# Another order of the front of an eight-core transformer block

## The chip, the cores and the metric

One Trainium2 chip, all 8 cores, each with one batch element of the block: x of 1024 x 128 floats, and the same weights on each core. The cores exchange nothing. The metric is the device time in microseconds of the slowest core, median over the runs shown.

## The reference, cut to what matters

```python
mod = (silu(c) @ wmod).reshape(8, 6, 1, -1)
sa, ca, ga, sb, cb, gb = (mod[:, i] for i in range(6))
ga = (2 * (ga >= 0) - 1) * maximum(abs(ga), 0.25)      # gb alike
h = layernorm(x) * (1 + ca) + sa
q, k, v = h @ Wq.T + bq, h @ Wk.T + bk, h @ Wv.T + bv
x = x + ga * (softmax(causal(q @ k.T) / sqrt(128)) @ v)
h = layernorm(x) * (1 + cb) + sb
y = square(relu(h @ W_fc.T)) @ W_proj.T
mem, count = 0, 0
for _ in range(5):
    mem = 0.9 * mem + y - (mem > 1)
    count += mem > 1
x = x + gb * count / 5
```

The five steps of the neuron are a function of y alone, so the kernel counts how many of five thresholds y passes.

## The kernel before

The 1024 rows of x are eight tiles of 128 rows; two tiles make a chunk (0 to 3). There are no loops over the data: each engine has its own list of calls, written out by hand in the order in which it runs them, and waits on semaphores where an operand comes from another engine. So every list is a queue in order: what stands behind a waiting call waits too.

The steps, with the names used below:

- Modulation. silu of c is made on ACT (exp) and DVE. PE's `modulation_a` (MODA) gives scale and shift of the first layer norm, `modulation_b` (MODB) those of the second and the two gates. DVE reads both; `gate_diagonals` builds diag_ga and diag_gb.
- Layer norm 1 of chunk c: DVE `statistics1(c)` (two bn_stats, two bn_aggr, one add; it waits for the load of x), POOL `deviation1(c)` (a power; for chunk 0 also the negated mean and a shift), then `normalise1(c)` gives z, on ACT for chunk 0, on DVE for chunks 1 to 3.
- T1(c), PE `t1(c)`: two transposes of z. ACT `key_high_part(c)` reads the bank twice, scaling: key_h in fp32r and key in fp32. POOL `key_low_part(c)` makes key_l, the rest. Every product of scores is made of such high and low parts in three passes (`three`, L306 to L308).
- M and `q_weight`: Wq.T Wk, copied by ACT (`scale_m`), low part by DVE (`m_low_part`). Q(c), PE `query(c)`, needs m and key_l of its chunk. ACT `q_high_part(c)` reads it with the bias column (QBIAS), DVE `q_low_part(c)` makes q_l.
- VALUE, PE `value_weight`: Wv with ga folded in, through diag_ga; ACT `copy_value`. V(c), PE `value_rows(c)`, copied by ACT (chunks 0 and 2) or DVE (1 and 3). ROWS, PE `output_rows`: the bias row and the gate row, copied by ACT (`copy_rows`) and added by POOL (`add_bias_row`).
- Scores of tile t, PE `score(t)` (S0 to S7): needs q_l of its chunk. Tiles 0 to 3 have one PSUM bank each; tiles 4 and up take two banks, 4 those of 0 and 1, 5 those of 2 and 3, 6 those of 4, and 7 those of 5. So S6 waits until `exponential(4)` has read tile 4's scores, S7 for `exponential(5)`. DVE `maximum(t)` then ACT `exponential(t)` give the probabilities with the row sum; DVE `invert_sum(t)`.
- PT(t, h), PE `transpose_probs`, copied by ACT or DVE (`copy_probs`); A(t), PE `attend(t)`; DVE `first_residual(t)`. Then layer norm 2, T2, FC (up), DN (down), the counts and the second residual.
- `split_wfc` on ACT makes the high part of W_fc, which POOL uses much later; `keep_busy(n)` on PE are n filler matmuls of 512 columns, whose result nobody reads.

All PE steps but the scores share a ring of four PSUM banks in the order of the list `WORK_ORDER`: step i takes bank i mod 4, and waits until the reader of step i - 4 is done:

```python
def work_bank(step):
    i = WORK_ORDER.index(step)
    if i >= RING:
        pe.wait_ge(*bank_reader(WORK_ORDER[i - RING]))
    return work[:, i % RING, :]
```

Loads go through SP's queue in this order: x chunk 0, the columns (c, bq, bv), wmod for MODA, x chunk 1, wmod for MODB, x chunks 2 and 3, Wv, W_fc, W_proj. ACT's queue loads Wq and Wk. The change touches none of them.

Of the kernel before, what the change touches and what calls it, by code (L numbers as in the profile page):

```python
# [46 lines left out]
def build(nc, x, columns, w_mod, w_qk, wv, w_fc_t, w_proj_t, out):  # L47
# [42 lines left out]
    def tiles(c):  # L90
        first, n = CHUNKS[c]
        return range(first, first + n)
# [16 lines left out]
    def part_rows(o):  # L109
# [8 lines left out]


    WORK_ORDER = [  # L120
# [16 lines left out]
    with ctx:  # L137
# [163 lines left out]
        def _(pe):  # L301
# [53 lines left out]
            def keep_busy(n):  # L355


                for _ in range(n):
                    mm(scores[:, BLOCKS - 1, :], warm[:, 0:P], warm[:, :], start=True, stop=True)  # L359
# [51 lines left out]
            def t1(c):  # L411

                dst = work_bank(("T1", c))
                pe.wait_ge(const_step, 8)
                pe.wait_ge(z1_ready[c], len(tiles(c)))
                for i, t in enumerate(tiles(c)):
                    last = nc.tensor.transpose(dst[:, i * P:(i + 1) * P], z1[:, t, :], ident[:, :])
                last.then_inc(work_ready, 1)

            def query(c):  # L420
                dst = work_bank(("Q", c))
                pe.wait_ge(m_step, 3)
                pe.wait_ge(key_low[c], 1)
                three(dst[:, 0:width(c)], m_h[:, :], m_l[:, :], key_h[:, cols(c)], key_l[:, cols(c)])\
                    .then_inc(work_ready, 1)
# [26 lines left out]
            def value_rows(c):  # L452

                dst = work_bank(("V", c))
                pe.wait_ge(value_step, 1)
                pe.wait_ge(key_joined[c], 1)
                for i, t in enumerate(tiles(c)):
                    last = mm(dst[:, i * P:(i + 1) * P], key[:, t * P:(t + 1) * P], wv_ga[:, :], start=True, stop=True)  # L458
                last.then_inc(work_ready, 1)
# [48 lines left out]
            keep_busy(2)  # L508
            q_weight()
            modulation_a()  # L510
            keep_busy(5)
            modulation_b()
            keep_busy(3)
            t1(0)
            keep_busy(3)
            q_bias_column()
            keep_busy(2)
            t1(1)
            keep_busy(5)
            value_weight()  # L520
            query(0)
            keep_busy(1)
            t1(2)
            value_rows(0)
            output_rows()
            query(1)
            score(0)
            value_rows(2)
            score(1)
            t1(3)  # L530
            query(2)
            value_rows(1)
            score(2)
            transpose_probs(0, 0)
            value_rows(3)
            score(3)
            attend(0)
            score(4)
            transpose_probs(2, 0)
            transpose_probs(1, 0)  # L540
            query(3)
            score(5)
            transpose_probs(3, 0)
            attend(1)
            score(6)
# [35 lines left out]
        def _(act):  # L581
# [116 lines left out]
            normalise1(0)  # L698
            scale_bq()
            scale_m()  # L700
            widen()
            key_high_part(0)
            copy_q_bias()
            split_wfc()
            key_high_part(1)
            copy_value()
            q_high_part(0)
            key_high_part(2)
            copy_values(0)
            copy_rows()  # L710
            q_high_part(1)
            copy_values(2)
            exponential(0)
            key_high_part(3)
            q_high_part(2)
            exponential(1)
            exponential(2)
            exponential(3)
            copy_probs(1, 0)
            q_high_part(3)  # L720
            exponential(4)
            exponential(5)
            copy_probs(4, 0)
# [25 lines left out]
        def _(dve):  # L749
# [161 lines left out]
            silu_rest()  # L911
            statistics1(1)
            modulation_a()
            statistics1(2)
            normalise1(1)
            modulation_b()
            m_low_part()
            gate_diagonals()
            normalise1(2)
            statistics1(3)  # L920
            q_low_part(0)
            normalise1(3)
            q_low_part(1)
            maximum(0)
            invert_sum(0)
            copy_values(1)
            maximum(1)
            q_low_part(2)
            copy_probs(0, 0)
            copy_values(3)  # L930
            maximum(2)
            maximum(3)
            maximum(4)
            copy_probs(2, 0)
            first_residual(0)
            invert_sum(2)
            q_low_part(3)
            invert_sum(1)
            invert_sum(4)
            maximum(5)  # L940
# [39 lines left out]
        def _(pool):  # L980
# [76 lines left out]
            constants()  # L1057
            deviation1(0)
            deviation1(1)
            deviation1(2)  # L1060
            key_low_part(0)
            key_low_part(1)
            deviation1(3)
            key_low_part(2)
            key_low_part(3)
# [50 lines left out]
```

## Time and profile before

| | us |
|---|---|
| median of 3 runs (lowest, highest) | 59.69 (59.55, 60.35) |
| the profiled execution | 59.81 |
| its spans, cores 0 to 7 | 57.3, 57.4, 57.4, 57.3, 56.9, 57.2, 57.9, 57.0 |
| busy on core 6: PE, DVE, ACT, POOL | 49.5, 43.3, 30.2, 24.9 |
| mean granted TensorE clock, core 6 | 0.976 |

The span runs from the first to the last instruction of a core; the profiled execution's own time is 1.91 us longer than the longest span. All rows are of core 6, the slowest, unless a core is named. Times are counted from the start of the span. In a timeline, a row may merge several instructions of one line (xcount). A duration shown for PE runs until its result has drained, so that the next matmul starts some 0.14 us ahead of the end shown. The bracket at the end of a row is idle time ahead of it and what ended it.

### The profile page before, as it was taken

What the parts mean: (1) busy time and instruction counts of PE and PEld (TensorE: products, weight loads), DVE (VectorE), ACT (ScalarE), POOL (GpSimd) and SP (SyncE); (2) the same over time, 40 slices, a digit from 0 to 9 for tenths busy, and PEclk for the clock granted to TensorE, in tenths of its full rate; (3) what the DMA queues carried; (4) which work ended last, traced back from release to release, by engine and by line L of the source; (5) the groups of instructions that cost most, each with busy time, mean ns of one, the idle gap of its engine ahead of it and who ended that gap; (6) DMA issues with size and microseconds to landing.
All of it is one profiled execution on the core that took longest, in us unless ns stands there. A gap on an engine that the chain in (4) does not pass through costs nothing.

```text
span 57.9 us, 1167 instructions; the slowest of 8 cores (56.9 to 57.9 us)
## 1 busy us (share of the span) xinstructions
PE 49.5 (85%) x375; PEld 43.3 (75%) x376; DVE 43.3 (75%) x143; ACT 30.2 (52%) x70; POOL 24.9 (43%) x48
## 2 busy tenths in 40 slices
PE   4997899989999999999999999999999999930000
PEld 3674566648998798987998989999999999920000
DVE  0007435999766959989899876776999999999940
ACT  1701392848967489269685755059876377000000
POOL 5502540851805400000899453607504069889500
PEclk9999999999999999999999999999999999999955
DMA  0367974000000000000000000000000000022022
GB/s 0 100 146 168 293 216 178 33 0 0 0 11 0 0 0 6 6 0 0 0 0 0 11 0 0 0 0 0 0 0 0 0 0 17 4 88 88 0 91 91
DMA packets 3222, 2.24 MB, mean 39 GB/s; under 512 B 400, under 2 KB 2832, under 8 KB 3216
## 3 DMA queue, kind: packets, MB, share of 16 engines
q1 hardware_dynamic: 3072, 2.03, 13.2%
q10 hardware_dynamic: 144, 0.13, 0.7%
q8 instruction: 3, 0.05, 0.4%
q14 instruction: 3, 0.02, 0.2%
HBM read 1.64 MB, written 0.52 MB: 37 GB/s over the span
## 4 chain that ended last, share of the span: by engine, by line
PE 44%; DVE 32%; DMA 11%; SPq 4%; ACT 3%; issue 2%
PE work L471 14%; DMA x_in<-x 11%; DVE spikes L884 8%; PE work L448 7%; DVE act L891 7%; PE scores L306 4%; PE scores L307 4%; PE scores L308 4%; PE work L458 3%; DVE spikes L880 3%; DVE more_spikes L884 3%; DVE spikes_all L903 2%; DVE more_spikes L880 2%; SPq L274 1%; PE work L479 1%
## 5 line engine op out<-in xcount | busy, mean ns | idle before, releaser
L471 PE MATMUL work<-values,probs_t 128*128 128x128 f32 x72 | 9.0, 277 | 0.0
L471 PEld LDWEIGHTS work<-values,probs_t 128*128 128x128 f32 x72 | 8.4, 192 | 0.1
L503 PE MATMUL work<-wproj_sb,act 128*128 128x128 f32 x64 | 7.8, 275 | 0.0
L1016 POOL TENSOR_TENSOR rstd<-var,minus_half 128x2 f32<-128x2 f32 x4 | 3.2, 810 | 10.1 <-DVE var L808 10.1
L503 PEld LDWEIGHTS work<-wproj_sb,act 128*128 128x128 f32 x64 | 7.5, 191 | 0.0
L652 ACT ACTIVATE probs<-scores,neg_max 128x128 f32<-128x128 f32 (+7 forms) x8 | 5.9, 741 | 2.9 <-DVE neg_max L827 2.9
L801 DVE BATCH_NORM_STATS2 stats<-x_in 128x6 f32<-128x128 f32 x8 | 1.9, 282 | 6.9 <-DMA x_in<-x 6.9
L827 DVE TENSOR_REDUCE neg_max<-scores 128x1 f32<-128x128 f32 (+7 forms) x8 | 5.9, 749 | 0.8 <-PE scores L442 0.8
L359 PE MATMUL scores<-const-bfloat16-1.0 128*128 128x512 bf16 x20 | 5.5, 380 | 0.0
L1028 POOL TENSOR_TENSOR h_l<-h,h_h 128x256 fp32r<-128x256 f32 x4 | 2.9, 730 | 5.8 <-ACT h L674 5.8
L680 ACT ACTIVATE relu<-work 128x512 f32<-128x512 f32 x8 | 4.7, 598 | 1.1 <-PE work L308 0.8
L448 PE MATMUL work<-ident,probs 128*128 128x128 f32 x36 | 5.2, 275 | 0.0
L862 DVE TENSOR_SCALAR z<-x,mv,rstd 128x128 f32<-128x128 f32 x8 | 4.3, 577 | 1.0 <-POOL rstd L1016 1.0
L306 PE MATMUL work<-h_h,wfc_h 128*128 128x256 f32 x16 | 4.8, 301 | 0.0
L306 PE MATMUL scores<-key_h,q_h 128*128 128x512 f32 (+2 forms) x12 | 4.7, 390 | 0.0
L353 PE MATMUL scores<-const-bfloat16-1.0 128*128 128x256 bf16 x21 | 4.0, 373 | 0.8 <-PEq L1109 0.8
L1005 POOL TENSOR_TENSOR rstd<-var,minus_half 128x2 f32<-128x2 f32 x4 | 2.8, 702 | 4.1 <-DVE var L808 4.1
L307 PE MATMUL work<-h_h,wfc_l 128*128 128x256 f32 x16 | 4.5, 279 | 0.0
L308 PE MATMUL work<-h_l,wfc_h 128*128 128x256 f32 x16 | 4.5, 278 | 0.0
L659 ACT ACTIVATE probs_t<-work 128x512 f32<-128x512 f32 (+2 forms) x7 | 3.4, 519 | 2.0 <-PE work L448 1.9
L891 DVE TENSOR_TENSOR act<-relu 128x512 f32<-128x512 f32 x6 | 4.1, 720 | 0.5 <-ACT relu L680 0.5
L1022 POOL TENSOR_TENSOR key_l<-key,key_h 128x256 fp32r<-128x256 f32 x4 | 2.9, 734 | 3.0 <-ACT key L633 3.0
(117 smaller groups left out, 125.8 us busy)
## 6 DMA issues: line engine op xcount, KB each, us to landing
x_in<-x SPq DMA_DIRECT2D x4, 128.0 KB, 5.3
wmod_sb<-w_mod SPq DMA_DIRECT2D x1, 256.0 KB, 5.0
wfc_sb<-w_fc_t SPq DMA_DIRECT2D x1, 256.0 KB, 6.2
wproj_sb<-w_proj_t SPq DMA_DIRECT2D x1, 256.0 KB, 6.3
out<-y_out SPq DMA_DIRECT2D x4, 64.0 KB, 1.5
out<-y_out SPq DMA_DIRECT2D x2, 128.0 KB, 1.8
wqk_sb<-w_qk ACTq DMA_DIRECT2D x1, 128.0 KB, 3.7
wmod_sb<-w_mod SPq DMA_DIRECT2D x1, 128.0 KB, 4.0
```

The costliest lines, as they stand in the source:

```text
L306: mm(dst, a_h, b_h, start=start, stop=False)
L307: mm(dst, a_l, b_h, start=False, stop=False)
L308: return mm(dst, a_h, b_l, start=False, stop=stop)
L359: mm(scores[:, BLOCKS - 1, :], warm[:, 0:P], warm[:, :], start=True, stop=True)
L448: last = nc.tensor.transpose(dst[:, (kt % BLOCKS) * P:(kt % BLOCKS + 1) * P], probs[t][:, kt * P:(kt + 1) * P], ident[:, :])
L471: last = mm(dst[:, 0:D], probs_t[t][:, kt, :], values[:, kt, :], start=kt == 0, stop=kt == t)
L503: last = mm(dst[:, i * P:(i + 1) * P], act2[c][:, j, own], wproj_sb[:, j, :], start=j == 0, stop=j == NF - 1)
L652: nc.scalar.activation(probs[t][:, :], score_bank(t)[:, 0:(t + 1) * P], ACT.Exp, bias=neg_max[:, t:t + 1], accum_out=row_sum[:, t:t + 1])\
L680: nc.scalar.activation(relu[c][:, u * n:(u + 1) * n, :].rearrange("p j t -> p (j t)"), src[:, 0:n * width(c)], ACT.Relu).then_inc(relu_rea ...
L827: v.reduce_max(neg_max[:, t:t + 1], score_bank(t)[:, 0:(t + 1) * P], AX.X, negate=True)\
L884: v.scalar_tensor_tensor(count[:, own, :], src, thetas[n], count[:, own, :], ALU.is_gt, ALU.add).then_inc(output_step[o], 1)
L891: v.tensor_tensor(act2[c][:, own, :], relu[c][:, own, :], relu[c][:, own, :], ALU.mult)\
```

## The change

It changes the order of calls in the four lists, and `WORK_ORDER` with them. No call is added or removed but fillers: `keep_busy` goes from 21 matmuls to 12.

- PE: T1(0) ahead of MODB, T1(1) ahead of QBIAS, Q0 ahead of VALUE, Q1, S0 and S1 ahead of T1(2) and the rows; S3 ahead of Q2; S4 and Q3 ahead of V3 and A0, and S5 ahead of PT(1, 0).
- DVE: statistics of chunk 2 behind the modulation and the gates; q_low_part(0) ahead of normalise1(2), q_low_part(2) ahead of maximum(3), q_low_part(3) ahead of copy_values(3).
- ACT: key_high_part(0) ahead of the two broadcasts of `widen`; q_high_part(0) and q_high_part(1) earlier; q_high_part(3) ahead of copy_probs(1, 0); split_wfc from behind copy_q_bias to behind copy_probs(1, 0), ahead of exponential(4).
- POOL: deviation1(2) behind the low parts of keys 0 and 1.

```diff
--- before.py
+++ after.py
@@ -118,9 +118,9 @@
 
 
     WORK_ORDER = [
-        ("M",), ("MODA",), ("MODB",), ("T1", 0), ("QBIAS",), ("T1", 1), ("VALUE",), ("Q", 0), ("T1", 2), ("V", 0),
-        ("ROWS",), ("Q", 1), ("V", 2), ("T1", 3), ("Q", 2), ("V", 1), ("PT", 0, 0), ("V", 3), ("A", 0),
-        ("PT", 2, 0), ("PT", 1, 0), ("Q", 3), ("PT", 3, 0), ("A", 1), ("PT", 4, 1), ("PT", 4, 0), ("PT", 5, 0),
+        ("M",), ("MODA",), ("T1", 0), ("MODB",), ("T1", 1), ("QBIAS",), ("Q", 0), ("VALUE",), ("Q", 1), ("V", 0),
+        ("T1", 2), ("ROWS",), ("V", 1), ("Q", 2), ("T1", 3), ("V", 2), ("PT", 0, 0), ("Q", 3), ("V", 3), ("A", 0),
+        ("PT", 2, 0), ("PT", 1, 0), ("PT", 3, 0), ("A", 1), ("PT", 4, 1), ("PT", 4, 0), ("PT", 5, 0),
         ("PT", 5, 1), ("A", 4), ("A", 5), ("PT", 6, 0), ("PT", 7, 1), ("PT", 7, 0), ("PT", 6, 1), ("T2", 0),
         ("A", 3), ("A", 2), ("T2", 2), ("A", 7), ("A", 6), ("T2", 1), ("FC", 0, 0), ("FC", 0, 1), ("FC", 2, 0),
         ("FC", 2, 1), ("FC", 1, 0), ("DN", 1), ("T2", 3), ("FC", 1, 1), ("DN", 4), ("DN", 0), ("FC", 3, 0),
@@ -508,38 +508,36 @@
             keep_busy(2)
             q_weight()
             modulation_a()
-            keep_busy(5)
+            keep_busy(4)
+            t1(0)
             modulation_b()
-            keep_busy(3)
-            t1(0)
-            keep_busy(3)
+            keep_busy(2)
+            t1(1)
             q_bias_column()
             keep_busy(2)
-            t1(1)
-            keep_busy(5)
+            query(0)
             value_weight()
-            query(0)
-            keep_busy(1)
+            keep_busy(2)
+            query(1)
+            value_rows(0)
+            score(0)
+            score(1)
             t1(2)
-            value_rows(0)
             output_rows()
-            query(1)
-            score(0)
-            value_rows(2)
-            score(1)
-            t1(3)
-            query(2)
             value_rows(1)
             score(2)
+            score(3)
+            query(2)
+            t1(3)
+            value_rows(2)
             transpose_probs(0, 0)
+            score(4)
+            query(3)
             value_rows(3)
-            score(3)
             attend(0)
-            score(4)
             transpose_probs(2, 0)
+            score(5)
             transpose_probs(1, 0)
-            query(3)
-            score(5)
             transpose_probs(3, 0)
             attend(1)
             score(6)
@@ -698,26 +696,26 @@
             normalise1(0)
             scale_bq()
             scale_m()
+            key_high_part(0)
             widen()
-            key_high_part(0)
+            key_high_part(1)
             copy_q_bias()
-            split_wfc()
-            key_high_part(1)
+            q_high_part(0)
             copy_value()
-            q_high_part(0)
+            q_high_part(1)
+            copy_values(0)
             key_high_part(2)
-            copy_values(0)
             copy_rows()
-            q_high_part(1)
+            exponential(0)
+            exponential(1)
+            q_high_part(2)
+            key_high_part(3)
             copy_values(2)
-            exponential(0)
-            key_high_part(3)
-            q_high_part(2)
-            exponential(1)
             exponential(2)
             exponential(3)
+            q_high_part(3)
             copy_probs(1, 0)
-            q_high_part(3)
+            split_wfc()
             exponential(4)
             exponential(5)
             copy_probs(4, 0)
@@ -911,30 +909,30 @@
             silu_rest()
             statistics1(1)
             modulation_a()
-            statistics1(2)
+            m_low_part()
             normalise1(1)
             modulation_b()
-            m_low_part()
             gate_diagonals()
+            statistics1(2)
+            q_low_part(0)
             normalise1(2)
             statistics1(3)
-            q_low_part(0)
+            maximum(0)
+            q_low_part(1)
+            maximum(1)
             normalise1(3)
-            q_low_part(1)
-            maximum(0)
             invert_sum(0)
             copy_values(1)
-            maximum(1)
+            maximum(2)
             q_low_part(2)
+            maximum(3)
             copy_probs(0, 0)
+            maximum(4)
+            q_low_part(3)
             copy_values(3)
-            maximum(2)
-            maximum(3)
-            maximum(4)
             copy_probs(2, 0)
             first_residual(0)
             invert_sum(2)
-            q_low_part(3)
             invert_sum(1)
             invert_sum(4)
             maximum(5)
@@ -1057,9 +1055,9 @@
             constants()
             deviation1(0)
             deviation1(1)
-            deviation1(2)
             key_low_part(0)
             key_low_part(1)
+            deviation1(2)
             deviation1(3)
             key_low_part(2)
             key_low_part(3)
```

## Rows read from the trace of the kernel before

**Rows 1.** List of cores: span and mean granted clock.
```profile
core 0: 57.3 us, clock 0.977
...
core 6: 57.9 us, clock 0.976
```

**Rows 2.** Timeline of DVE on core 0: start us, us, line, xcount.
```profile
8.10 0.49 DVE L801 BATCH_NORM_STATS2 stats<-x_in 128x6 f32<-128x128 f32 x2 [0.56 <-DMA x_in<-x]
```

**Rows 3.** Timeline of PE on core 6, front: start us, us, line, xcount.
```profile
6.53 1.25 PE L359 MATMUL scores<-const-bfloat16-1.0 128*128 128x512 bf16 x5
7.73 1.05 PE L363 MATMUL work<-silu,wmod_sb 128*128 128x1 f32 x8
...
10.96 0.38 PE L417 MATMUL work<-ident,z 128*128 128x128 f32 x2
...
12.66 0.46 PE L399 MATMUL work<-diag_ga,wv_sb 128*128 128x128 f32 x2 [0.24 <-DVE diag_ga L791]
```

**Rows 4.** Windows, core 6: stretch, its us, busy (x) by engine, PEclk.
```profile
12.66:38.00 25.34, 25.30 (x199) 23.04 (x200) 21.12 (x64) 16.28 (x39) 10.10 (x14) 1.00 0.01 2
```

**Rows 5.** Timeline of PE on core 6, middle.
```profile
19.83 0.48 PE L306 MATMUL scores<-key_h,q_h 128*128 128x512 f32 x1
...
21.96 0.40 PE L306 MATMUL scores<-key_h,q_h 128*128 128x512 f32 x1
...
23.08 0.61 PE L448 MATMUL work<-ident,probs 128*128 128x128 f32 x4
...
23.89 0.48 PE L306 MATMUL scores<-key_h,q_h 128*128 128x512 f32 x1
...
26.17 0.48 PE L306 MATMUL scores<-key_h,q_h 128*128 128x512 f32 x1
```

**Rows 6.** Timeline of ACT on core 6, front and middle.
```profile
6.80 0.88 ACT L640 ACTIVATE z<-x_in,shift,rstd 128x128 f32<-128x128 f32 x2 [1.77 <-POOL shift L1011]
...
9.71 0.47 ACT L630 ACTIVATE key_h<-work,scale_ab 128x256 fp32r<-128x256 f32 x1 [1.05 <-PE work L417]
10.08 0.47 ACT L633 ACTIVATE key<-work,scale_ab 128x256 f32<-128x256 f32 x1
...
10.86 0.63 ACT L625 ACTIVATE wfc_h<-wfc_sb 128x512 fp32r<-128x512 f32 x1
...
21.79 0.39 ACT L659 ACTIVATE probs_t<-work 128x256 f32<-128x256 f32 x1 [0.34 <-PE work L448]
...
22.53 0.79 ACT L652 ACTIVATE probs<-scores,neg_max 128x640 f32<-128x640 f32 x1
23.21 0.20 ACT L652 ACTIVATION_READ_ACCUMULATOR probs<-scores,neg_max 128x1 f32 x1
```

**Rows 7.** Timeline of DVE on core 6, front and middle.
```profile
9.32 0.48 DVE L801 BATCH_NORM_STATS2 stats<-x_in 128x6 f32<-128x128 f32 x2 [1.51 <-DMA x_in<-x]
...
10.13 0.60 DVE L817 TENSOR_SCALAR z<-x_in,mv,rstd 128x128 f32<-128x128 f32 x2
...
11.10 0.63 DVE L780 TENSOR_TENSOR gate_size<-gate_size,gate_negated 128x2 f32<-128x2 f32 x1
...
14.16 0.48 DVE L822 SCALAR_TENSOR_TENSOR q_l<-work,q_bias,q_h 128x256 fp32r<-128x256 f32 x1
...
23.52 0.94 DVE L827 TENSOR_REDUCE neg_max<-scores 128x1 f32<-128x768 f32 x1
```

**Rows 8.** Timeline of POOL on core 6, front.
```profile
10.30 0.72 POOL L1005 TENSOR_TENSOR rstd<-var,minus_half 128x2 f32<-128x2 f32 x1 [1.84 <-DVE var L808]
...
12.36 0.74 POOL L1022 TENSOR_TENSOR key_l<-key,key_h 128x256 fp32r<-128x256 f32 x1 [0.65 <-ACT key L633]
```

**Rows 9.** DMA issues: size, us from issue to landing.
```profile
wv_sb<-wv SPq DMA_DIRECT2D x1, 64.0 KB, 6.0
```

**Rows 10.** Windows behind PE's last matmul, core 6.
```profile
51.30:55.70 4.40, 0.00 (x0) 0.00 (x0) 4.28 (x11) 0.00 (x0) 2.95 (x5) 0.94 0.17 52
55.00:57.90 2.90, 0.00 (x0) 0.00 (x0) 0.65 (x2) 0.00 (x0) 0.00 (x0) 0.52 0.29 90
```

## Prediction

> **What bounds the kernel now.** I read the list of cores first [rows 1]. The slowest core, 6, has a span of 57.9 us and a granted clock of 0.976; core 0 needs 57.3 us, and the eight lie between 56.9 and 57.9. Core 6 stands out for one reason: its third pair of x tiles arrives late. Its statistics of chunk 2 begin at 9.32, on core 0 at 8.10 [rows 2]. DVE has to pass that chunk before it forms the gates, so on core 6 the value weight starts at 12.66 after a wait of 0.24 us for diag_ga [rows 3]. On the other cores that wait is hidden behind the filler matmuls.
>
> Then the windows [rows 4]: from the value weight at 12.66 to 38.0 PE is busy for 25.30 of 25.34 us, at clock 1.00. The chain that ended last is PE alone over this stretch; behind it come ACT and then DVE to the end. So up to 38 the date of one PE instruction decides all: what moves "scores of tile 7" (S7, first matmul at 26.17 [rows 5]) moves the end by as much, in both directions, as no idle time is left behind it to take up a delay. I follow S7.
>
> **The front, part by part (core 6; my estimates, from the durations named).** The loads and their queues are not touched. PE issues the same real work in another order and 12 instead of 21 fillers of 512 columns. A filler is 0.24 us (five in 1.20) [rows 3]; those taken away save nothing by themselves, since PE then waits for operands.
>
> 1. T1(0) moves ahead of MODB. z of chunk 0 is ready at about 7.7 (ACT, 6.80 + 0.88 [rows 6], unchanged), so T1(0) goes at 7.8 and takes 0.22. MODB, 1.05 us for its eight instructions less 0.14 of overlap [rows 3], then covers 8.04 to 8.95. Two fillers end at 9.42. This costs MODB 0.3 us against the 7.73 of before, covered by the fillers.
> 2. DVE no longer waits for x chunk 2: m_low goes at 8.3, z of chunk 1 (0.60 for two [rows 7]) from 8.5 to 9.1. T1(1) starts at 9.42 and lands at 9.80; before it started at 10.96 (0.38 long [rows 3]). So the gain here is 1.5 us, and the late x chunk of core 6 (9.3) has lost its say.
> 3. Gates: MODB lands at 9.09, the small operations follow, and gate_size waits as before for POOL (0.63 [rows 7], POOL now being in key_low(0) from 9.2 to 9.96, 0.74 [rows 8]); diag_ga is ready at about 10.7. Q0 ends at 10.8, so VALUE starts at 10.8 where it was 12.66: 1.85 us early. If gate_size were not held, Q0 would hide the difference. The load of the value weight takes 6.0 us to land [rows 9] and is issued at 4.2, behind seven others on SP, so it is there at 10.2; a DMA 0.6 slower would begin to cost.
> 4. ACT after T1(1): key_high and key, twice 0.47 with starts 0.37 apart [rows 6], 9.84 to 10.68; POOL key_low(1) 10.82 to 11.56; Q1 at 11.70, V0 12.06, S0 12.50, S1 12.93, T1(2) 13.36, output rows 13.58 to 14.24.
> 5. Statistics of chunk 2 now stand behind the gates: 0.81 (9.32 to 10.13 [rows 7]), 10.6 to 11.4; POOL's power, 0.72 [rows 8], to 12.23 (it starts when key_low(1) ends); z(2) 12.27 to 12.87; statistics of chunk 3 to 13.6; maximum(0); q_low(1), 0.48 [rows 7], to 14.28. V1 takes the bank that q_low(1) has read, so PE waits from 14.24 to 14.42. Price 0.2. S2 then goes at 14.87, S3 at 15.46, Q2 at 16.24 to 16.60.
> 6. S4 needs q_low(2). Q2 lands at 16.84, q_high(2) takes 0.47 (an ACT pass of the same shape as key's [rows 6]) to 17.35, q_low(2) 0.48 to 17.87, and PE starts S4 at about 18.0 (semaphore hand-off 0.04, on PE 0.14, as VALUE behind diag_ga). T1(3), V2 and PT(0,0) cover only up to 17.38, so PE idles 0.6 us; DVE, which has q_low(2) in its queue ahead of maximum(3), idles about 1 us too. S4 was at 19.83 [rows 5]: still 1.8 us early.
>
> **Where the gain goes.** Before, PE went from S4 at 19.83 to the end of S5 at 23.08 in 3.25 us, with PT(2,0), PT(1,0) and Q3 in it [rows 5]. Now PT(1,0) leaves that stretch, and V3 and A0 come in: four 128x128 instructions are 0.61 less 0.16 of drain, 0.45 [rows 5], so − 0.22 (two) + 0.45 (four) + 0.2 (two) = 3.68. S5 ends at 21.68, and only then comes PT(1,0). The copy of PT(1,0) stands in ACT's queue ahead of exponential(4), and now split_wfc stands between them. Before, PT(1,0) was transposed ahead of S5, and exponential(4) ran beside S5. Now: PT(1,0) lands at 22.06, its copy takes 0.39 and split_wfc 0.63, each less the 0.1 by which ACT starts the next pass early (as key behind key_high), exponential(4) with its accumulator read 0.88 (22.53 to 23.41) [rows 6]. It ends at 23.84, against 23.41 before. It was released by maximum(4) at 20.2, so it lies 2.7 us in a queue. Behind it wait PE (S6 takes the banks of tile 4's scores: 23.84 + 0.14 = 23.98, before 23.89 [rows 5]; PT(3,0) and A1 cover to 23.0, so PE idles 1.0 us), and DVE, whose invert_sum(4) stands ahead of maximum(5): maximum(5) at 23.95, before 23.52 [rows 7], hence exponential(5) ended at 25.92 instead of 25.49. PT(5,0) needs that: 26.06. Its four transposes take 0.45, so S7 starts at 26.5, against 26.17: 0.3 us later than before. What was 1.8 us early at S4 is spent: S4 to S7 was 6.34 us and becomes 8.5.
>
> Split_wfc is the plainest item: before it ran at 10.86 [rows 6] in a hole of ACT where it cost nothing; its cover is gone and it costs 0.53 in full. POOL's wfc_l stands far behind and is not affected. Key_low(3), add_bias_row(0) and first_residual(0) are done by 18.96, 19.7 and 21.9, ahead of A1.
>
> **Sum.** The profiled execution took 59.81 us (span 57.9 and 1.91 around it), 0.12 over the median of 59.69. Core 6: 59.81 + 0.3 = 60.1. The other cores lose more, since they had no wait for x chunk 2: at a span 0.6 shorter [rows 1] and a new front up to 0.3 earlier than core 6's they lose 0.6, which brings them to 57.9, still under core 6's 58.2. Against the median I get 60.0 to 60.3 and take 60.1.
>
> Bounds of what the trace does not show: the hand-offs. About twelve of them lie between T1(1) and S7, and rows give 0.04 between ACT and DVE and up to 0.14 towards PE and POOL; with 0.05 less or more each the sum moves by 0.6 either way. That z(3) is held by POOL's key_low(2) for 0.4 us (z pairs of 0.60 without it [rows 7]) is in the sum, and would be hidden by the wait for q_high(2) anyway.
>
> **Rivals.**
> *The gain stays.* If exponential(4) were not behind the copy and split_wfc (or PE hadn't to wait for it), PE would run on without idle from VALUE: 12.66 − 10.81 = 1.85, plus Q0 that is now ahead of it (0.37), less one filler (0.24) = 1.98 us, 57.8. For it speaks that PE was the chain throughout; against it, S6 waits for exponential(4) by a semaphore, and ACT runs its queue in order. 8%. In between, a wait shorter than mine because S4 comes by 17.3 gives 58.7 to 59.4: 14%.
> *The queues slip further (slower).* One place decides: q_low(1) on DVE, behind normalise1(2), the statistics of chunk 3 and maximum(0), releases V1 and S2. Each 0.1 later is 0.1 on S7, as nothing absorbs it before exponential(4). It was priced at 14.28; from 15.1 on the kernel is over 2% slower (2% is 1.2 us, about what a measurement of this kernel can tell from no change). A second POOL hold of 0.7 us on z(2) and one of 0.3 would do that: 61.1. Speaks against it: POOL has only the powers and two key_low there, and they don't overlap z(2) in my dates. 12%.
> *The clock falls (slower).* PE would idle 0.6 us at 17.4, 1.0 at 23.0. In the old trace PE does nothing from 51.3 to 55.7 and the granted clock of that stretch is still 0.94; only after 55 is it 0.52, the lower level [rows 10]. So gaps of this size should leave it at 2.4 GHz. If it fell at the gap before S6, S6, the transposes and S7 (2.28 us from 23.89 to 26.17 and 1.5 of S7 [rows 5]) would run at half speed: + 3.8, 63.9. 5%. The Trainium skill (TensorE: Matmul & The Clock Gate, Part 1: The HAM clock gate) says that the array drops to half its clock once it has been idle and returns when kept busy, which speaks against a change that removes nine fillers; by that rule, taken strictly, the sum would be the 63.9 of this rival, by the rows it is 60.1.
> *It changes nothing in the path*, with the front early and everything else in place, is the forecast in other words, with 59.4 to 59.9: part of its range.
>
> **Numbers.** The forecast, early front paid back at exponential(4), with its own range 59.4 to 60.9: 61%. The gain stays 8%, shorter wait 14%, queues slip 12%, clock 5%. Faster by over 2% (under 58.5): the 8% and a little of the 14%, 0.10. Slower by over 2% (over 60.9): 12 and 5%, 0.17. Within: 0.73. The range 58.8 to 61.2 leaves out the first rival, a sixth of the shorter waits, the clock and the worst of the slipping queues, in all about 0.2.
>
> **What would show it.** Right: T1(1) near 9.4, VALUE near 10.8 on all cores and no effect of x chunk 2's arrival; PE waits of 0.6 us ahead of S4 (for q_l) and about 1 us ahead of S6 (for probs); ACT idle near 20.3 to 22.1 until PT(1,0), then copy, wfc_h, exponential(4) back to back; maximum(5) started later than 23.5 with DVE waiting nearly 2 us for probs; from S7 to the end the same length as before. Wrong: S6 starting well before 23.5, with no wait for probs; or VALUE later than 11.5; or a granted clock under 0.9 between 17 and 27; or a longer stretch behind S7, with idle PE between 27 and 38.

## Result: 0.9% slower, and the front's gain gone before tile 7's scores

Over 20 executions of each kernel in turn, the changed kernel takes 1.0091 times as long as the one before (95% interval 1.0049 to 1.0133), about 0.54 us on a median of 59.84: slower, and inside 2%. Every ratio in this document compares only executions near the fastest of their kernel; the plain medians, 61.0 against 59.84 us, lie further apart because in 9 of the changed kernel's 20 executions at least one core ended late, by more than 1.5 us over the fourth-shortest, which comes back under the hardware findings.

In the profiled execution the slowest core is one of those late ones. So the rows below are of core 6, whose granted clock was 1.00 up to PE's end, and which looks like cores 1, 3, 5 and 7. The list of cores (cores 0, 2 and 4 are the late ones):

```profile
core 0: 60.5 us, clock 0.951
...
core 4: 60.0 us, clock 0.933
...
core 6: 57.5 us, clock 0.963
```

The PE timeline of the changed kernel on core 6 (start us, us, line; the bracket is idle time and what ended it). It answers to [rows 3] and [rows 5]:

```profile
7.44 1.00 PE L363 MATMUL work<-silu,wmod_sb 128*128 128x1 f32 x8
...
8.73 0.38 PE L417 MATMUL work<-ident,z 128*128 128x128 f32 x2
...
10.30 0.46 PE L399 MATMUL work<-diag_ga,wv_sb 128*128 128x128 f32 x2
...
16.87 0.27 PE L448 MATMUL work<-ident,probs 128*128 128x128 f32 x1
17.45 0.50 PE L306 MATMUL scores<-key_h,q_h 128*128 128x512 f32 x1 [0.31 <-DVE q_l L820]
...
20.00 0.48 PE L306 MATMUL scores<-key_h,q_h 128*128 128x512 f32 x1
...
21.21 0.82 PE L448 MATMUL work<-ident,probs 128*128 128x128 f32 x6
22.17 0.68 PE L471 MATMUL work<-values,probs_t 128*128 128x128 f32 x4
23.46 0.47 PE L306 MATMUL scores<-key_h,q_h 128*128 128x512 f32 x1 [0.61 <-ACT probs L650]
...
25.92 0.48 PE L306 MATMUL scores<-key_h,q_h 128*128 128x512 f32 x1
```

MODB starts at 7.44, T1(1) at 8.73, VALUE at 10.30, S4 at 17.45, S5 at 20.00, PT(1,0) at 21.21, A1 at 22.17, S6 at 23.46, S7 at 25.92. Up to S4 everything is early: S4 stood at 19.83. Then S4 to S7 takes 8.47 us where it took 6.34 [rows 5]. What it waits for is on ACT (same core, answers to [rows 6]):

```profile
19.29 0.48 ACT L644 ACTIVATE q_h<-work,q_bias 128x256 fp32r<-128x256 f32 x1 [0.18 <-PE work L308]
21.64 0.38 ACT L657 ACTIVATE probs_t<-work 128x256 f32<-128x256 f32 x1 [1.87 <-PE work L448]
21.92 0.62 ACT L623 ACTIVATE wfc_h<-wfc_sb 128x512 fp32r<-128x512 f32 x1
22.44 0.79 ACT L650 ACTIVATE probs<-scores,neg_max 128x640 f32<-128x640 f32 x1
23.11 0.20 ACT L650 ACTIVATION_READ_ACCUMULATOR probs<-scores,neg_max 128x1 f32 x1
```

ACT has done q_high(3) at 19.8, is idle until 21.64 for PT(1,0), copies it, runs split_wfc (wfc_h), and only then exponential(4), which ends at 23.31. DVE on the same core (answers to [rows 7]) shows who waits behind it:

```profile
13.29 0.47 DVE L820 SCALAR_TENSOR_TENSOR q_l<-work,q_bias,q_h 128x256 fp32r<-128x256 f32 x1
...
16.91 0.48 DVE L820 SCALAR_TENSOR_TENSOR q_l<-work,q_bias,q_h 128x256 fp32r<-128x256 f32 x1 [1.02 <-ACT q_h L644]
...
18.88 0.82 DVE L825 TENSOR_REDUCE neg_max<-scores 128x1 f32<-128x640 f32 x1 [0.69 <-PE scores L442]
...
23.35 0.17 DVE L844 RECIPROCAL row_rec<-row_sum 128x1 f32<-128x1 f32 x1 [1.88 <-ACT probs L650]
23.43 0.94 DVE L825 TENSOR_REDUCE neg_max<-scores 128x1 f32<-128x768 f32 x1
```

maximum(4) (18.88) had released exponential(4) at 19.7; it started 2.7 us later. invert_sum(4) waited 1.88 us for it and maximum(5) came at 23.43; before, it came at 23.52 [rows 7], so on this core nothing is left of the gain there. From S7 on nothing differs: S7 to the end of the span is 31.7 us before (57.9 less 26.17) and 31.6 in the changed kernel (57.5 less 25.92), and the window from 26 to 38 us reads, beside [rows 4]:

```profile
26.00:38.00 12.00, 12.00 (x101) 11.22 (x100) 10.00 (x33) 6.93 (x15) 6.83 (x9) 1.00 0.01 1
```

PE is busy 12.00 of 12.00 us there, so the delay at S7 is the delay at the end.

Absolute dates differ between cores by when the second half of wmod lands, so the kernels are compared below by one length: from the start of MODB to the start of S7, the median over those cores of a profiled execution whose mean granted clock from 5 to 28 us was above 0.99. This length does not count what is placed ahead of MODB, fillers among it. The brackets are the lowest and highest core.

| kernel | MODB to S7, us | S4 to S7, us | ratio to before (95% interval) |
|---|---|---|---|
| before | 17.88 (17.77 to 18.44) | 6.33 | 1 |
| changed | 18.49 (18.47 to 18.49) | 8.47 | 1.0091 (1.0049 to 1.0133) |
| split_wfc in idle time | 17.95 | 7.94 | none (only one execution to compare, 59.58 us) |
| exponential(4) ahead | 17.44 (17.40 to 18.33) | 7.43 | 0.9936 (0.9892 to 0.9980) |
| both | 17.45; again 17.43 | 7.43; 7.42 | 0.9894 (0.9816 to 0.9971); again 0.9927 (0.9876 to 0.9979) |
| PT(1,0) ahead of S5 | 17.65 (17.62 to 18.56) | 7.64 | 0.9958 (0.9905 to 1.0010) |
| both, Q2 ahead of S3 | 17.38 | 7.81 | 0.9903 (0.9851 to 0.9955) |
| the same, 17 fillers | 17.93 | 7.82 | 1.0056 (1.0012 to 1.0100) |
| before, split_wfc late | 18.19 | 6.69 | 1.0049 (1.0005 to 1.0094) |
| before, 12 fillers | 17.74 (17.14 to 18.18) | 6.33 | 0.9902 (0.9833 to 0.9970) |
| before, gates first | 18.25 | 6.32 | 1.0073 (1.0025 to 1.0122) |
| before, gates first, 12 fillers | 17.84 | 6.34 | 1.0005 (0.9952 to 1.0059) |
| the same, 15 fillers | 17.97 | 6.34 | 1.0026 (0.9971 to 1.0081) |

The length explains the verdict: 0.61 us more than before, 0.54 measured. The two wide brackets of the new order are one core each on which x chunk 1 came late: z of chunk 1 was then ready only 2.1 us behind MODB's start, T1(1) waited 0.7 and 0.8 us for it, and S7 came 0.9 us later although the clock stayed at 1.00. So the change took chunk 2's arrival out of the path and put chunk 1's into it.

### The profile page after: what moved, and what is told of

Read it like the earlier page. It is cut to its first block, busy times and chain, and to the rows that moved or that the text cites. A ratio compares the mean times of both kernels' runs of the same rounds, so it can differ in the third digit from the quotient of the medians.

```text
span 60.5 us, 1150 instructions; the slowest of 8 cores (57.5 to 60.5 us)
## 1 busy us (share of the span) xinstructions
PE 49.6 (82%) x367; PEld 43.8 (72%) x367; DVE 42.5 (70%) x143; ACT 29.9 (49%) x70; POOL 25.0 (41%) x48
## 4 chain that ended last, share of the span: by engine, by line
PE 47%; DVE 26%; DMA 11%; ACT 6%; SPq 3%; issue 2%
PE work L471 13%; DMA wmod_sb<-w_mod 11%; DVE spikes L882 8%; DVE act L889 6%; PE work L448 6%; PE scores L306 5%; PE scores L308 4%; PE scores L307 4%; PE scores L359 3%; DVE spikes L878 3%; DVE more_spikes L882 3%; PE work L458 2%; PE work L363 2%; DVE spikes_all L901 2%; DVE more_spikes L878 2%
## 5 line engine op out<-in xcount | busy, mean ns | idle before, releaser
L448 PEld LDWEIGHTS work<-ident,probs 128*128 128x128 f32 x36 | 3.9, 141 | 0.4 <-DVE probs_t L832 0.2
```

Source lines behind the costliest of these rows:

```text
L448: last = nc.tensor.transpose(dst[:, (kt % BLOCKS) * P:(kt % BLOCKS + 1) * P], probs[t][:, kt * P:(kt + 1) * P], ident[:, :])
```

## Experiments

**Is it ACT's queue?** Three kernels move calls on ACT alone. First split_wfc:

```diff
             exponential(1)
+            split_wfc()
             q_high_part(2)
...
             copy_probs(1, 0)
-            split_wfc()
             exponential(4)
```

> The changed kernel with split_wfc alone moved, on ACT, from ahead of exponential(4) into the idle time ahead of q_high_part(2), where ACT waits about 1.3 us for PE. Theory (gain paid back in ACT's queue): PE's wait for exponential(4) ahead of S6 falls from about 0.6 (and the gaps beside it) by 0.53, S7 starts 0.5 us earlier after S4 (8.0 instead of 8.5), and the kernel is 0.5 us faster than the changed one, level with the kernel before (ratio to before about 1.00). Rival (PE's stream is the bound, the wait is harmless): no difference to the changed kernel (ratio 1.009).

Measured: S4 to S7 takes 7.94 instead of 8.47, MODB to S7 17.95, 0.54 less. With one execution to compare there is no ratio; the median over the spans of all its cores is 57.5 us, where the changed kernel has 58.0 and the one before 57.4. Both lengths say that split_wfc's 0.53 us were in the path in full.

```diff
+            exponential(4)
             copy_probs(1, 0)
             split_wfc()
-            exponential(4)
             exponential(5)
```

> The changed kernel with exponential(4) alone moved, on ACT, ahead of copy_probs(1, 0); split_wfc stays behind that copy, now ahead of exponential(5). Theory: exponential(4) starts near 19.8 instead of 22.4, S6 follows A1 without a wait for probs, S4 to S7 takes about 7.5 instead of 8.5 us, and the kernel is 1.0 us faster than the changed one (ratio to before about 0.992). Rival (q_low and DVE are the bound there): maximum(5) does not come earlier, and the time stays at 1.009.

Measured: 0.9936, MODB to S7 1.05 us shorter than in the changed kernel. ACT of that kernel, core 3:

```profile
19.83 0.48 ACT L644 ACTIVATE q_h<-work,q_bias 128x256 fp32r<-128x256 f32 x1 [0.16 <-PE work L308]
20.28 0.80 ACT L650 ACTIVATE probs<-scores,neg_max 128x640 f32<-128x640 f32 x1
20.98 0.20 ACT L650 ACTIVATION_READ_ACCUMULATOR probs<-scores,neg_max 128x1 f32 x1
22.18 0.39 ACT L657 ACTIVATE probs_t<-work 128x256 f32<-128x256 f32 x1 [1.01 <-PE work L448]
22.46 0.62 ACT L623 ACTIVATE wfc_h<-wfc_sb 128x512 fp32r<-128x512 f32 x1
22.98 0.90 ACT L650 ACTIVATE probs<-scores,neg_max 128x768 f32<-128x768 f32 x1
```

exponential(4) begins right behind q_high(3), the copy and split_wfc fall into the time in which DVE works on maximum(5), and exponential(5) follows at 22.98. The theory held: S4 to S7 takes 7.43 us (about 7.5 expected), the ratio is 0.9936 (about 0.992).

Both moves together:

> Both moves of the two runs before together. Theory: as exponential(4) ahead of the copy, since split_wfc then stands where DVE's maximum(5) is waited for anyway: 1.0 us faster than the changed kernel, at most 0.2 us more; ratio to before 0.988 to 0.992. Rival (the two gains add up): 1.5 us faster than the changed kernel, ratio 0.984.

Measured twice: 0.9894 and 0.9927, MODB to S7 17.45 and 17.43. The second move adds nothing to the first (17.44), so the two gains don't add up: it is one wait, and once exponential(4) is out of it split_wfc stands in time that is free. The repeat's ratio lies just above the 0.986 to 0.992 that was expected of it.

> The kernel with both ACT moves once more, for a narrower interval beside the kernels of this call: ratio to before 0.989 plus or minus 0.003, if it stands.

This is the order of the change with part of its front's gain kept, and its ratios are under those of both kernels. Over all executions its median, 59.68 and 59.79, is hardly under the 60.0 and 59.97 of the kernel before beside it. And not all of it is due to the order: the old order with as few fillers, below, has a ratio of 0.9902 too, from only two executions. By the length the order is worth 0.3 us more than the fillers alone (17.44 against 17.74); the ratios can't tell the two apart.

**Or PE's order?** The same wait undone from the other side:

```diff
             transpose_probs(2, 0)
+            transpose_probs(1, 0)
             score(5)
-            transpose_probs(1, 0)
```

> The changed kernel with PT(1, 0) alone moved on PE, from behind S5 to ahead of it, as in the kernel before. Theory: PE waits some 0.3 us for q_low(3), which frees its bank, then ACT copies PT(1, 0) and runs split_wfc and exponential(4) beside S5; exponential(4) ends 0.7 us earlier, and the kernel is 0.7 us under the changed one (ratio to before 0.997). Rival (the bank wait eats it): ratio above 1.003.

Measured: 0.9958, MODB to S7 17.65, 0.84 less than changed. So the placing of PT(1,0) behind S5 was worth more than split_wfc, though less than exponential(4)'s place behind both. The 0.2 us by which this kernel stays behind the one with exponential(4) ahead do not lie where the bank is waited for: S6 comes 5.17 us behind S4 on core 0, against 5.15 there on core 3. They lie between S6 and S7 (2.46 against 2.28): exponential(4) still stands behind the copy and split_wfc, so that maximum(5) starts at 23.13, 5.14 behind S4, against 3.99:

```profile
23.13 0.94 DVE L825 TENSOR_REDUCE neg_max<-scores 128x1 f32<-128x768 f32 x1
```

**Does a late exponential(4) cost in the old kernel too?**

```diff
             copy_q_bias()
-            split_wfc()
             key_high_part(1)
...
             q_high_part(3)
+            split_wfc()
             exponential(4)
```

> The kernel before with split_wfc alone moved, on ACT, from behind copy_q_bias to directly ahead of exponential(4). Theory (each delay of exponential(4) beyond its slack is a delay of S7): exponential(4) ends 0.53 later, of which 0.15 is slack, so S7 comes 0.4 us later and the ratio to before is 1.006. Rival (split_wfc costs only because the front is early): ratio 1.000.

Measured: 1.0049, S4 to S7 6.69 instead of 6.33. Of 0.53 us ACT time, 0.36 reach S7, the rest was slack: 0.17, where the forecast had 0.15. The queue ahead of exponential(4) is critical with either front.

**What would a better S4 bring?** The gap ahead of S4 (the 0.31 us wait and what lies around it) was attacked in the kernel with both moves:

```diff
             score(2)
-            score(3)
             query(2)
+            score(3)
```

> Both ACT moves (split_wfc into the idle time, exponential(4) ahead of the copy) and on PE query(2) ahead of score(3). Theory: Q2 waits about 0.1 us for key_low(2), q_low(2) is ready 0.7 us earlier, PE's gap ahead of S4 closes (0.3 to 0.5 us), and the time is another 0.3 us under the kernel with both moves: ratio to before 0.984 to 0.988. Rival (maximum(5) and exponential(5) set S7): no change to 0.989.

Measured: 0.9903, MODB to S7 17.38, 0.06 less. A miss: the forecast ratio was 0.984 to 0.988. S4 does start 0.4 us earlier, but Q3 behind it then waits for key_low(3), whose T1(3) stands where it stood. PE of core 7, then of core 3 of the kernel with both moves (their MODB starts at 8.00 and 7.92):

```profile
17.55 0.48 PE L306 MATMUL scores<-key_h,q_h 128*128 128x512 f32 x1
...
19.14 0.36 PE L306 MATMUL work<-key_h,m_h 128*128 128x256 f32 x1 [0.22 <-POOL key_l L1020]
...
20.48 0.47 PE L306 MATMUL scores<-key_h,q_h 128*128 128x512 f32 x1
```

```profile
17.93 0.50 PE L306 MATMUL scores<-key_h,q_h 128*128 128x512 f32 x1 [0.31 <-DVE q_l L820]
...
20.48 0.48 PE L306 MATMUL scores<-key_h,q_h 128*128 128x512 f32 x1
```

S4 17.55 against 17.93, S5 20.48 in both: the gap moved from ahead of S4 to ahead of Q3.

**The fillers alone:**

```diff
             modulation_a()
-            keep_busy(5)
+            keep_busy(4)
             modulation_b()
-            keep_busy(3)
+            keep_busy(2)
             t1(0)
-            keep_busy(3)
+            keep_busy(1)
             q_bias_column()
-            keep_busy(2)
+            keep_busy(1)
             t1(1)
-            keep_busy(5)
+            keep_busy(1)
             value_weight()
```

> The kernel before with 12 instead of 21 fillers (4, 2, 1, 1, 1, 1 in place of 5, 3, 3, 2, 5, 1) and nothing else. Theory (fillers only hide waits): the value weight starts as soon as diag_ga is there, 1 us earlier on cores whose x chunk 2 arrives early, not at all on the slowest; time 0 to 0.5 us under before (ratio 0.992 to 1.0), granted clock 1.00 up to PE's end. Rival (the fillers hold the clock): on some cores the granted clock falls under 0.9 somewhere between 8 and 16 us, and those cores end 2 us later.

Measured: a ratio of 0.9902 that rests on two executions, with the median over all twelve at 60.34 against 60.0. Both theories had a part: on cores whose x chunk 2 came early MODB to S7 is down to 17.14, on one with a late chunk it is 18.18; and one core, whose MODB waited for its load until 9.32, had a granted clock of 0.50 from 10 us on and ended at 60.5 us.

And five fillers back in the kernel that has Q2 ahead of S3:

```diff
-            keep_busy(4)
+            keep_busy(5)
             t1(0)
             modulation_b()
-            keep_busy(2)
+            keep_busy(3)
...
-            keep_busy(2)
+            keep_busy(3)
             query(0)
+            keep_busy(1)
             value_weight()
-            keep_busy(2)
+            keep_busy(3)
```

> The kernel with query(2) ahead of score(3), with 5 more fillers in the front: 5, 3, 3, 1, 3 in place of 4, 2, 2, 0, 2, 17 in all. Theory (fillers cover late loads so that the clock holds): on a core whose loads come in time Q1 is 0.3 to 0.7 us later and the ratio to before 0.99 to 0.995; executions in which the granted clock of a core falls between 9 and 16 us become as rare as in the kernel before, so that the median over all executions comes nearer to the lowest. Rival (the dips have nothing to do with the fillers): as many late cores as with 12 fillers.

Measured: 1.0056, 1.5% above the same order with 12, and outside the forecast of 0.99 to 0.995. MODB to S7 grows by 0.55 (17.38 to 17.93), inside the forecast 0.3 to 0.7; the ratio grew by more, some 0.9 us. Of the rest, 0.3 us lie ahead of MODB, where one of the five fillers went: MODA to MODB takes 1.82 us, with 12 fillers 1.52 (medians of eight cores). Only 1 of 96 core executions ended late.

**The other parts of the front alone, on the kernel before:**

```diff
             modulation_a()
-            statistics1(2)
+            m_low_part()
             normalise1(1)
             modulation_b()
-            m_low_part()
             gate_diagonals()
+            statistics1(2)
             normalise1(2)
...
-            deviation1(2)
             key_low_part(0)
+            deviation1(2)
             key_low_part(1)
```

> The kernel before, all 21 fillers and PE's and ACT's order as they are, with the gates ahead of the statistics of chunk 2 on DVE, and on POOL the power of chunk 2 between the low parts of keys 0 and 1. Theory (on most cores the value weight is set by PE's own stream with its fillers, on a core with a late x chunk 2 by diag_ga): VALUE unchanged on most cores, the 0.2 to 0.5 us of the latest core gained, ratio 0.995 to 1.000. Rival (z of chunk 2 becomes late for T1(2)): PE waits ahead of T1(2), ratio above 1.003.

Measured: 1.0073; the rival won. The gates are early (diag_ga at 9.92 on core 6, VALUE at 11.81, set by the fillers), but z of chunk 2 is late, and T1(2) has kept its place ahead of V0. DVE, POOL and PE of that core:

```profile
9.92 0.28 DVE L791 TENSOR_SCALAR diag_ga<-ident,gate_ab 128x128 f32<-128x128 f32 x1
10.12 0.48 DVE L801 BATCH_NORM_STATS2 stats<-x_in 128x6 f32<-128x128 f32 x2
...
11.82 1.15 DVE L817 TENSOR_SCALAR z<-x_in,mv,rstd 128x128 f32<-128x128 f32 x2 [0.80 <-POOL rstd L1005]
```

```profile
10.23 0.73 POOL L1022 TENSOR_TENSOR key_l<-key,key_h 128x256 fp32r<-128x256 f32 x1 [1.99 <-ACT key L633]
11.10 0.69 POOL L1005 TENSOR_TENSOR rstd<-var,minus_half 128x2 f32<-128x2 f32 x1
11.90 0.73 POOL L1022 TENSOR_TENSOR key_l<-key,key_h 128x256 fp32r<-128x256 f32 x1
```

```profile
11.81 0.38 PE L399 MATMUL work<-diag_ga,wv_sb 128*128 128x128 f32 x2
...
13.12 0.41 PE L417 MATMUL work<-ident,z 128*128 128x128 f32 x2 [0.34 <-DVE z L817]
```

The statistics of chunk 2 now start at 10.12, behind the gates, so that its power starts at 11.10 and z at 11.82; and the z pair takes 1.15 us instead of 0.60 [rows 7], as POOL runs key_low(1) beside it. T1(2) starts 5.74 us behind MODB; on an early core of the kernel before it was 5.34.

With 12 fillers, and T1(2) moved behind V0 and the rows on PE:

```diff
             query(0)
             keep_busy(1)
-            t1(2)
             value_rows(0)
             output_rows()
+            t1(2)
             query(1)
```

> The kernel before with the gates first, 12 fillers, and on PE T1(2) behind V(0) and the output rows, everything behind Q1 as in the kernel before (so PT(1, 0) ahead of S5, split_wfc early). Theory: the front's gain without the queue that pays it back: VALUE at 10.8 to 11.0, S7 0.7 us earlier than in the kernel before with 12 fillers, ratio 0.975 to 0.982. Rival (the later steps have no slack for an early front whatever their order): ratio 0.99, with new waits for probs or q_low on PE between 17 and 27.

Measured: 1.0005, MODB to S7 17.84. A clear miss: 0.975 to 0.982 was forecast. VALUE did come 2.78 us behind MODB (before: 4.54), and PE's waits on core 6 name what took it back:

```profile
PE work L306 <- DVE q_l L822: 0.7, 1, 0.7
PE work L306 <- POOL key_l L1022: 0.2, 1, 0.2
```

Q1 takes the bank that q_low(0) reads, and q_low(0) stands on DVE behind z(2) and the statistics of chunk 3, which this experiment left in their old order. In the changed kernel q_low(0) goes ahead of normalise1(2). So these parts of the front gained nothing without that one; no run moved q_low(0) alone, so that it would have been enough is not shown.

Three of the fillers back in it:

```diff
             modulation_a()
-            keep_busy(4)
+            keep_busy(5)
             modulation_b()
-            keep_busy(2)
+            keep_busy(3)
...
             t1(1)
-            keep_busy(1)
+            keep_busy(2)
             value_weight()
```

> The same with 15 fillers (5, 3, 1, 1, 2, 1). Theory: each of the 3 fillers is 0.24 us on PE's stream up to VALUE, so 0.7 us later than with 12: ratio 0.987 to 0.993, with fewer executions in which a core's clock falls. Rival (diag_ga sets VALUE): same time as with 12.

Measured: 1.0026, 17.97; the ratio was forecast at 0.987 to 0.993, a miss. MODB to S7 grows by 0.13, and MODA to MODB, where the third filler stands, from 1.31 to 1.53: 0.35 in all, not 0.7. The bound behind them was q_low(0): the rival of that run was nearer, with q_low(0) in diag_ga's place.

## Why the prediction came out as it did

- *Front, points 1 to 4.* Right in the main. Counted from MODB, forecast against core 6: T1(1) 1.38 and 1.29, VALUE 2.77 and 2.86, S4 9.97 and 10.01. The x chunk 2 lost its say: the five cores whose clock held lie within 0.02 us of each other (18.47 to 18.49), where those of before spread over 0.67. Two things were off. MODB was to lose 0.3 us; MODA to MODB took 1.54 us before (median of eight cores) and 1.52 after (of the five). And that x chunk 1 would take chunk 2's place on a late core was not seen.
- *Point 5, V1 behind q_low(1)* and *point 6, S4 behind q_low(2).* Right in kind: DVE idles 1.02 us ahead of q_low(2), and S4 starts 0.58 after PT(0,0), which takes 0.11 of it; of the 0.47 left the list of waits gives 0.31 to q_l. I had 0.6.
- *Where the gain goes.* Right, and shown by three experiments that undo it in three ways. Forecast 8.5 us from S4 to S7, measured 8.47; split_wfc 0.53, measured 0.53 and 0.54. It is half of the 1.05 us that exponential(4) wins by going ahead of everything. The forecast had one wait of PE of 1.0 us ahead of S6; the rows have two: A1 starts at 22.17, right behind the end of PT(1,0)'s copy (21.64 + 0.38), and S6 waits another 0.61.
- *Sum.* The mis-sized term is the loss of the slowest core. I took 0.3 us for a core with a late x chunk 2 and 0.6 for the others, and put the forecast near the first, at 0.4 over the median, as if the slowest core's lag behind the others would shrink. Nor does the 0.3 stand: it was MODB's loss, which did not come. Without it a core like core 6 of before loses next to nothing (18.44 to 18.49), an ordinary one 0.6 (17.88 to 18.49), and 0.54 was measured. The lag did not shrink: in the executions that the ratio compares, the slowest core ends 0.47 us behind the median core in the changed kernel, and 0.35 to 0.5 in the kernel before. The working's own upper figure, 60.3, fits better than the 60.1 I took. The plain median, 61.0, lies only 0.2 under the upper end of the stated range; that it lies inside owes something to the width of the range, as what raised it, the late cores, was priced as a 5% rival.
- *The rival "the gain stays".* As a change that was not made it was right: with exponential(4) ahead S7 comes 1.05 us earlier. But it priced 1.98 us, 57.8, and the kernel with that move came out 0.4 us under before. On an ordinary core S4 is 1.53 us early, not 1.98 (MODB to S4 11.55 before, 10.02 changed), and S4 to S7 is still 1.10 longer (7.43 against 6.33). S4 to S5 is 0.43 longer, as V3 and A0 moved in and PT(1,0) out. S5 to S6 is 0.67 longer, as PT(1,0) moved in and A1 waits for its copy, which on core 3 ends at 22.57 with A1 at 22.71. That leaves 0.43.
- *The clock.* The step "gaps of this size should leave it at 2.4 GHz" held where it looked, at the two gaps behind S3 (granted clock 1.00 from 5 to 28 us on five cores). What it left out is the front, where nine fillers had gone and three of the eight cores fell to 0.50 for some 3 us. The 5% for that rival was too little for the median over all executions, 61.0, though not for the ratio.
- *Slipping queues.* Did not happen: q_low(1) ended 6.32 us behind MODB's start (13.29 + 0.47), forecast 6.24.

## What to carry to other kernels

When work is pulled forward, look for the first instruction that cannot follow because of what its own engine has queued ahead of it: exponential(4) had its operands 2.7 us before it ran. Place copies whose consumer is late, and weight preparations that nobody needs yet, behind the instruction that frees a bank, or in a stretch in which the engine waits anyway. A part of a reordering can be worth nothing or less alone (gates first: 1.0073; all of it with the queue mended: about 0.99), so test the whole with one suspect out as well as each part. And change one thing at a time: here the fillers went together with the order, and the old order without nine of them has about the same ratio, 0.9902, as the mended new one, from two executions.

## Hardware behaviour that was not expected

**Late cores, and a clock that falls in the front.** Core 4 of the profiled execution of the changed kernel. PE and DVE in the front, then the windows (stretch, its us, busy by engine, granted clock third from last):

```profile
9.86 0.41 PE L417 MATMUL work<-ident,z 128*128 128x128 f32 x2 [0.83 <-DVE z L815]
```

```profile
6.87 0.49 DVE L799 BATCH_NORM_STATS2 stats<-x_in 128x6 f32<-128x128 f32 x2 [1.37 <-DMA x_in<-x]
...
8.68 1.03 DVE L815 TENSOR_SCALAR z<-x_in,mv,rstd 128x128 f32<-128x128 f32 x2 [0.59 <-POOL rstd L1003]
```

```profile
9.00:10.00 1.00, 0.17 (x3) 0.17 (x2) 1.00 (x7) 0.16 (x1) 0.63 (x1) 1.00 0.34 124
10.00:11.00 1.00, 0.92 (x8) 0.82 (x9) 0.82 (x6) 0.69 (x2) 0.00 (x0) 0.99 0.14 55
11.00:12.00 1.00, 1.00 (x6) 0.95 (x5) 0.97 (x6) 0.38 (x3) 0.71 (x1) 0.50 0.00 0
14.00:15.00 1.00, 1.00 (x9) 0.94 (x9) 0.23 (x2) 0.60 (x2) 0.66 (x1) 0.80 0.00 0
15.00:16.00 1.00, 1.00 (x11) 0.95 (x11) 0.98 (x4) 0.27 (x1) 0.03 (x1) 1.00 0.07 16
```

x chunk 1 landed at 6.87, so z of chunk 1 ran into POOL's key_low(0) (8.91 to 9.63) and took 1.03 instead of 0.60; T1(1) found PE idle for 0.83 us, PE was busy 0.17 of the microsecond from 9 to 10, and from 11 to about 14.4 the granted clock was 0.50, the level of 1.2 GHz. The core ended at 60.0 us. Here z was ready 2.2 us behind MODB's start (7.55). In the kernel before T1(1) came 3.2 us behind it, with eight fillers between [rows 3], so that such a z would have cost PE nothing.

But such a wait is not always followed by a lower clock. Core 0 of the kernel with exponential(4) ahead, PE and the same windows:

```profile
10.18 0.41 PE L417 MATMUL work<-ident,z 128*128 128x128 f32 x2 [0.74 <-DVE z L815]
```

```profile
9.00:10.00 1.00, 0.44 (x2) 0.00 (x0) 1.00 (x3) 0.48 (x3) 0.72 (x1) 1.00 0.34 126
11.00:12.00 1.00, 0.93 (x7) 0.84 (x7) 0.96 (x7) 0.70 (x4) 0.39 (x1) 1.00 0.00 0
```

Core 3 of the kernel with PT(1,0) ahead (a wait of 0.76 us for the same z) and core 5 of the kernel before with split_wfc late (1.7 us for the load of wmod, 21 fillers) kept 1.00 as well. So a wait of PE stands ahead of the fall on core 4, and what decides between it and these others is open. The Trainium skill (TensorE: Matmul & The Clock Gate, Part 1: The HAM clock gate) says that an array that has been idle falls to half its clock. By that rule, the trace of core 4 agrees: the granted clock was 0.50 after PE's wait. The three other cores waited about as long or longer and kept the clock.

Over all executions with spans by core, I counted cores that ended more than 1.5 us after the fourth-shortest core of their execution: 25 of 920 with 21 fillers (three kernels), 4 of 192 with 15 or 17 (two), 57 of 800 with 12 (nine runs of eight kernels). That is 2.7%, 2.1% and 7.1%, and with 12 fillers nearly half of the executions have one (46 of 100). A late core need not have a low clock: core 5 of the kernel before with split_wfc late ended at 59.6 us with the clock at 1.00 from 5 to 28 us, as MODB waited for its load until 9.57. The mean granted clock is on record for every core, so a low clock can be counted by itself. In the profiled executions all 101 cores whose clock held from 5 to 28 us have a mean of 0.957 or more, and 9 of the 11 on which it fell have less. Below 0.957 were 15 of 920 cores with 21 fillers, 2 of 192 with 15 or 17 and 52 of 800 with 12, that is 1.6%, 1.0% and 6.5%. Of the late cores 13 of 25 were below it with 21 fillers, 44 of 57 with 12. So a low clock is about four times as frequent with 12 fillers. The old order with 12 fillers has no fewer late cores (9 of 96) than the new one, so it is not the order; how the fillers act is not shown.

**DVE beside POOL.** A pair of normalisations takes 0.60 us alone [rows 7] and 1.03 and 1.15 in the two rows above where it overlaps a subtraction on POOL. The Trainium skill (SBUF — State Buffer, Who interferes with whom) describes an exclusive lock on a port pair which those two engines share; by that rule the trace agrees: in the kernel with the gates first, the first z takes 0.89 us and ends only after key_low(1) has ended at 12.63, and the second, with POOL idle, takes 0.34. By the rows the first z started 0.08 us ahead of key_low(1) (11.82 and 11.90), so which of the two came first is not settled by them.
